# Half of the softmax shifts made by ScalarE as a bias, and a new order of the last steps, in a transformer block with mixture-of-experts

### What is the reference?

```python
q = (query @ Wq.T + bq).reshape(n, s, H, d).transpose(0, 2, 1, 3)
k = (key @ Wk.T + bk).reshape(n, t, H, d).transpose(0, 2, 1, 3)
v = (value @ Wv.T + bv).reshape(n, t, H, d).transpose(0, 2, 1, 3)
att = jnp.einsum('bhsd,bhtd->bhst', q, k) / jnp.sqrt(jnp.float32(d))
att = jnp.where(pad_mask == 0, jnp.float32(-1000000000.0), att)
att = jnp.where(subsq_mask == 0, jnp.float32(-1000000000.0), att)
prob = jax.nn.softmax(att, axis=-1)
out = jnp.einsum('bhst,bhtd->bhsd', prob, v)
...
logits = (xf @ Wr + br) / TAU
top_val, top_idx = jax.lax.top_k(logits, 2)
```

### Which lines change?

For the first half of a batch nothing changes: VectorE reduces and shifts, ScalarE takes one exponential of 128x1024. For the second half VectorE only reduces the maxima and scales them; ScalarE then takes eight exponentials of 128x128, one for each head, straight from PSUM, with the scaled negated maximum as bias. TensorE's next scores wait for the second exponential of the batch before, where they waited for its second shift. Around this, the steps of ScalarE and VectorE are put in another order: `cT` and `r` ahead of the first exponential, `ln1_apply` ahead of the second maximum, and in the last pair the choice of the second expert and the rank step later. The idle matmuls of a `spin` in the last pair go from four to one.

```diff
@@ -154,6 +154,8 @@
     fr = [ring_at + ((RING - 1) * SLOT_W + 2 * (W1S + W2S)) * 4]
     probT = put("probT", [P, 4, 4, P], f32, fr)
+    nmax1 = put("nmax1", [P, 2, 4], f32, fr)
+    nbias = put("nbias", [P, 2, 4], f32, fr)
     assert fr[0] <= ring_at + RING * SLOT_W * 4
     wk1 = [work_at[0]]
@@ -253,6 +255,7 @@
     scores_ready, shifted, maxed, exp_done, pt_ready, pt_copied, pv_done, normed = map(sem, (
         "scores_ready", "shifted", "maxed", "exp_done", "pt_ready", "pt_copied", "pv_done", "normed"))
+    max1_done, bias_of_max = sem("max1_done"), sem("bias_of_max")
     ot_copied, ot_ready = sem("ot_copied"), sem("ot_ready")
     added, idents_ready, setup_ready = sem("added"), sem("idents_ready"), sem("setup_ready")
     router_in = sem("router_in")
@@ -319,7 +322,7 @@
     def order(p, first, last):
         if last:
-            return ["n", "r", "l"]
+            return ["r", "n", "l"]
         if first:
             return AHEAD + PROJ + AHEAD
         todo = ["k0", "k1", "q0"] + (["n"] if batch_in(p) is not None else []) + ["q1", "v"]
@@ -563,7 +566,8 @@
             def scores(p, par, b):
                 if not (isinstance(p, int) and p == 0 and b == 0):
-                    pe.wait_ge(shifted, (p * 2 + b) * 2)
+                    pe.wait_ge(shifted, p * 2 + b)
+                    pe.wait_ge(exp_done, (p * 2 + b) * 2)
                 for j in range(4):
                     pe_.matmul(ps_s[:, j, :].rearrange("p (g t) -> p g t", g=4), ident_b[:, :],
                                mask_b[:, bass.ds(p * 2 + b, 1), :].broadcast_to([P, 4, P]), start=True, stop=False)
@@ -604,7 +608,7 @@
                     last = pe_.transpose(ps_o[:, g * P:(g + 1) * P], outT[:, g * P:(g + 1) * P], ident)
                 last.then_inc(ot_ready, 1)
-            SPIN = 4
+            SPIN = 1
             def spin(n, out=ps_o[:, 0:D]):
@@ -706,10 +710,10 @@
                 values(0, par, prev)
                 if tail:
                     put("cT", again=first)
+                put("r")
+                out_transposes(prev)
                 if last:
                     put("n")
-                put("r")
-                out_transposes(prev)
                 if tail:
                     put("xT", again=first)
                 put("l")
@@ -862,7 +866,8 @@
             x_group(0)
             prob_transposes(B - 1, 1)
             pe.wait_ge(converted, 1)
-            pe.wait_ge(shifted, UNITS)
+            pe.wait_ge(shifted, B)
+            pe.wait_ge(exp_done, UNITS)
             spin(SPIN, ps_s[:, 3, 0:D])
             prob_transposes(B - 1, 2)
             chunk_ups(0, 0, SH)
@@ -872,11 +877,12 @@
             chunk_ups(0, 2, SH)
             out_transposes(B - 1)
             chunk_ups(0, 3, SH)
+            pe.wait_ge(normed, B)
+            chunk_down(0, 0, SH)
             router("r", PAIRS - 1, PAIR_STEPS_END, 0)
-            chunk_down(0, 0, SH)
+            chunk_down(0, 1, SH)
             router("l", PAIRS - 1, PAIR_STEPS_END + 1, 1, PAIR_STEPS_END + 1)
             x_group(1)
-            chunk_down(0, 1, SH)
             pe.wait_ge(xb_free, PAIR_STEPS_END + 2)
             chunk_down(0, 2, SH)
             for g in range(1, FRONT_G):
@@ -989,10 +995,22 @@
                 sc.wait_ge(pv_done, batch * 4 + 4)
                 act.activation(outT[:, :], ps_o[:, :], ACT.Identity).then_inc(ot_copied, 1)
-            def exp(U, n):
-                sc.wait_ge(shifted, U + 1)
-                act.activation(prob[n % 2][:, :, :, :], prob[n % 2][:, :, :, :], ACT.Exp, scale=1.0 / HD ** 0.5)\
+            def exp_first(batch):
+                sc.wait_ge(shifted, batch + 1)
+                act.activation(prob[0][:, :, :, :], prob[0][:, :, :, :], ACT.Exp, scale=1.0 / HD ** 0.5)\
                     .then_inc(exp_done, 1)
+
+            def exp_second(batch, jj):
+
+                if jj == 0:
+                    sc.wait_ge(bias_of_max, batch + 1)
+                    if not (isinstance(batch, int) and batch == 0):
+                        sc.wait_ge(pt_ready, 4 * batch)
+                for g in range(4):
+                    last = act.activation(prob[1][:, jj, g, :], ps_s[:, 2 + jj, g * P:(g + 1) * P], ACT.Exp,
+                                          bias=nbias[:, jj, g:g + 1], scale=1.0 / HD ** 0.5)
+                if jj == 1:
+                    last.then_inc(exp_done, 1)
             def router(s, idx, bank):
                 if s == "r":
@@ -1034,9 +1052,10 @@
                     put("cT")
                     put("xT")
                     put("k0")
-                    exp(p * 4, 0)
+                    exp_first(p * 2)
                     put("k1")
-                    exp(p * 4 + 1, 1)
+                    exp_second(p * 2, 0)
+                    exp_second(p * 2, 1)
                     put("q0")
                     sc.wait_ge(masks_ready, 2)
                 else:
@@ -1059,11 +1079,12 @@
                 prob_copy(prev, 3)
                 put("v")
                 out_copy(prev)
-                exp(p * 4 + 2, 2)
                 put("cT", first)
                 put("r")
-                exp(p * 4 + 3, 3)
+                exp_first(p * 2 + 1)
                 put("xT", first)
+                exp_second(p * 2 + 1, 0)
+                exp_second(p * 2 + 1, 1)
             each_pair(sc, pair)
@@ -1307,22 +1328,29 @@
             ln1_stats(1)
             ln1_apply(1)
-            def softmax_shift(U, n, batch, between=None):
-
-                u = n % 2
+            def softmax_shift(batch, between=None):
+
                 ve.wait_ge(scores_ready, batch + 1)
-                src = ps_s[:, 2 * u:2 * u + 2, :].rearrange("p j (g t) -> p j g t", g=4)
-                if not (isinstance(U, int) and U == 0):
-                    ve.wait_ge(shifted, U)
+                src = ps_s[:, 0:2, :].rearrange("p j (g t) -> p j g t", g=4)
+                if not (isinstance(batch, int) and batch == 0):
+                    ve.wait_ge(shifted, batch)
                 vec.tensor_reduce(nmax[:, :, :], src, AX.X, ALU.max, negate=True).then_inc(maxed, 1)
                 if between:
                     between()
-                ve.wait_ge(maxed, U + 1)
-                if not (isinstance(U, int) and U < 2):
-                    ve.wait_ge(pt_ready, 2 * (U - 1))
-                vec.tensor_tensor(prob[n % 2][:, :, :, :], src,
+                ve.wait_ge(maxed, batch + 1)
+                if not (isinstance(batch, int) and batch == 0):
+                    ve.wait_ge(pt_ready, 4 * batch - 2)
+                vec.tensor_tensor(prob[0][:, :, :, :], src,
                                   nmax[:, :, :].rearrange("p j (g o) -> p j g o", o=1).broadcast_to([P, 2, 4, P]), ALU.add)\
                     .then_inc(shifted, 1)
+
+            def softmax_bias(batch):
+
+                ve.wait_ge(scores_ready, batch + 1)
+                vec.tensor_reduce(nmax1[:, :, :], ps_s[:, 2:4, :].rearrange("p j (g t) -> p j g t", g=4), AX.X, ALU.max,
+                                  negate=True).then_inc(max1_done, 1)
+                ve.wait_ge(max1_done, batch + 1)
+                vec.tensor_scalar(nbias[:, :, :], nmax1[:, :, :], 1.0 / HD ** 0.5, None, ALU.mult).then_inc(bias_of_max, 1)
             def norm(p, b):
@@ -1424,6 +1452,7 @@
             def rank_step(idx, bank, batch):
                 ve.wait_ge(xb_ready, idx + 1)
+                ve.wait_ge(xb_free, idx)
                 positions(step_bank[bank], batch).then_inc(xb_free, 1)
             def pair(p, par, first, last):
@@ -1442,11 +1471,12 @@
                     else:
                         step(s, 1 - par, idx, hi_index(s, p, first, again), bank)
-                softmax_shift(p * 4, 0, p * 2, (lambda: put("cT")) if first else None)
+                softmax_shift(p * 2, (lambda: put("cT")) if first else None)
                 if first:
                     put("xT")
                     ln1_stats(2)
-                softmax_shift(p * 4 + 1, 1, p * 2, lambda: put("k0"))
+                softmax_bias(p * 2)
+                put("k0")
                 put("k1")
                 if not first:
                     if further:
@@ -1460,24 +1490,28 @@
                     choose(0, 0)
                 if last:
                     choose(0, 1)
-                    choose(1, 1)
-
-                softmax_shift(p * 4 + 2, 2, p * 2 + 1)
-                if not first:
+
+                softmax_shift(p * 2 + 1)
+                if not first and not last:
                     ln2_apply(p - 1)
+                if further:
+                    ln1_apply(p + 2)
                 if isinstance(p, int) and p == PAIRS - 2:
                     ve.wait_ge(xb_free, index_of("n", p, first, last) + 1)
                     row_numbers(0)
-                softmax_shift(p * 4 + 3, 3, p * 2 + 1, lambda: put("q1"))
+                softmax_bias(p * 2 + 1)
+                put("q1")
                 if further:
                     put("cT", first)
-                    ln1_apply(p + 2)
```

(7 more changed lines are left out.)

### What does the profiler show before the change?

The page is one execution under the profiler, slowest core; times in us unless marked ns, Lnnn a source line. Parts: engine busy times, 40 slices in busy tenths (PEclk is TensorE's granted clock), DMA queues, the critical chain, the costliest instruction groups (busy, mean ns, idle before and its releaser), DMA issues.

```text
span 686.3 us, 15003 instructions
## 1 busy us (share of the span) xinstructions
PE 626.2 (91%) x4484; PEld 529.0 (77%) x4485; DVE 466.5 (68%) x1037; ACT 302.7 (44%) x677; POOL 349.5 (51%) x403
## 2 busy tenths in 40 slices
PE   7779889889899897878999999999999999999995
PEld 7558778768677787766788788878888788889995
DVE  7759768577783826756676667666766666765767
ACT  4346646565462342423344444444444444444332
POOL 3881001011016717794798398497889386000773
PEclk9989989898898988979999999999999999999998
DMA  9845551532832123443544535535645431100444
GB/s 282 308 173 197 216 196 48 214 129 103 313 125 94 38 93 101 154 147 112 172 168 132 169 136 170 168 122 176 220 142 173 144 112 58 40 28 24 115 134 122
DMA packets 47911, 98.97 MB, mean 144 GB/s; under 512 B 4736, under 2 KB 23808, under 8 KB 47872
## 3 DMA queue, kind: packets, MB, share of 16 engines
q1 hardware_dynamic: 36192, 50.40, 21.0%
q0 software_dynamic: 10976, 47.72, 20.8%
q10 hardware_dynamic: 704, 0.33, 0.2%
HBM read 57.15 MB, written 39.19 MB: 140 GB/s over the span
## 4 chain that ended last, share of the span: by engine, by line
PE 74%; DVE 12%; ACT 6%; issue 5%; POOL 2%; DMA 1%; DVEq 0%; ACTq 0%; SPq 0%; POOLq 0%
PE ps_s L788 25%; PE ps_o L821 9%; PE ps_o L822 4%; PE ps_t L585 4%; PE ps_s L750 4%; PE ps_t L798 3%; PE ps_s L573 3%; PE ps_t L514 2%; PE ps_x L514 2%; PE ps_s L568 2%; PE ps_o L595 2%; PE ps_x L612 1%; PE ps_s L798 1%; DVE x_all L1723 1%; PE ps_x L809 1%
## 5 line engine op out<-in xcount | busy, mean ns | idle before, releaser
L788 PE MATMUL ps_s<-ring,xTh 128*128 x516 | 152.9, 418 | 0.0
L1788 POOL TENSOR_TENSOR ring<-stage,ring 128x512 fp32r<-128x512 f32 x80 | 100.6, 1290 | 1.2
L821 PE MATMUL ps_o<-ring,hTh 128*128 x258 | 96.9, 413 | 4.5 <-DVE hTl L1616 4.5
L788 PEld LDWEIGHTS ps_s<-ring,xTh 128*128 128x128 f32 x516 | 89.0, 190 | 15.0 <-issue 0.3
L1607 DVE TENSOR_TENSOR ag<-ps_s,up_bias 128x512 f32<-128x512 f32 x129 | 88.8, 688 | 13.6 <-PE ps_s L788 11.2
L1776 POOL TENSOR_TENSOR ve<-mv,eps 128x2 f32<-128x2 f32 x16 | 4.0, 250 | 170.8 <-DVE mv L1349 157.3
L788 PE MATMUL ps_s<-ring,xTl 128*128 x258 | 80.9, 395 | 0.0
L985 ACT ACTIVATE probT<-ps_t 128x512 f32<-128x512 f32 x64 | 38.2, 598 | 82.2 <-PE ps_t L585 77.1
L822 PE MATMUL ps_o<-ring,hTl 128*128 x258 | 72.7, 282 | 0.0
L1098 ACT ACTIVATE ps_s<-ag 128x256 f32<-128x256 f32 x129 | 50.2, 389 | 44.1 <-DVE ag L1607 43.1
L1969 POOL DMA_INDIRECT gath<-rows_out,idx_out x32 | 32.3, 1009 | 67.2 <-DMA rows_out<-y_row 56.9
(11 more groups left out here) (274 smaller groups left out, 1430.7 us busy)
## 6 DMA issues: line engine op xcount, KB each, us to landing
rows_in<-y_row SPq DMA_DIRECT2D x8, 3328.0 KB, 12.5
stage<-in_w POOLq DMA_DIRECT2D x12, 1536.0 KB, 6.7
stage<-in_w POOLq DMA_DIRECT2D x12, 768.0 KB, 5.4
up_bias<-in_bias POOLq DMA_DIRECT2D x12, 768.0 KB, 4.6
xrow<-rows_in SPq DMA_DIRECT2D x43, 128.0 KB, 2.3
rows_out<-y_row SPq DMA_DIRECT2D x43, 128.0 KB, 1.7
cbuf<-in_ctx SPq DMA_DIRECT2D x8, 256.0 KB, 2.9
xn_all<-xn2p SPq DMA_DIRECT2D x8, 256.0 KB, 2.3
```

The lines of the kernel that those rows point to most:

```text
L788: last = pe_.matmul(ps_s[:, i, :], x[:, c, :], weights(place, off + c * 2 * HR + i * 2 * D, 2 * D), start=n == 0, stop=n == 5)
L821: pe_.matmul(ps_o[:, :], hTh[i][:, c, :], weights(place, a, 2 * D), start=i == 0 and c == 0, stop=False)
L1788: last = pool.tensor_tensor(lo_ap[:, c:c + PIECE], src[:, c:c + PIECE], hi_ap[:, c:c + PIECE].bitcast(f32), ALU.subtract)
```

### How fast was the old version?

| what | value |
|---|---|
| time, median of three runs | 685.15 us |
| the profiled execution's own time | 688.1 us |
| span in its trace | 686.3 us |
| TensorE busy | 626.2 us (91%) |
| VectorE busy | 466.5 us (68%) |
| ScalarE busy | 302.7 us (44%) |
| GpSimd busy | 349.5 us (51%) |
| chain that ended last | TensorE 74%, VectorE 12%, ScalarE 6% |
| 110 to 140 us (attention): busy TensorE, VectorE, ScalarE | 27.35, 21.77, 18.04 us |
| granted TensorE clock of 110 to 140 us, share of full speed | 0.89 |

### What was expected?

The prediction took TensorE to set the pace in the attention stage. Some 13 boundaries gave +26 us and fewer idle matmuls -6 us, for a forecast of 705 us, slower, 8 in 10 between 692 and 721.

### What happened to the run time?

Run time went up by 2.7%.

The kernel after takes 707.06 us (median of ten runs, 705.44 to 710.54), the kernel before 689.07 us beside it (684.73 to 692.35). The ratio is 1.0273, with a 95% interval of 1.0241 to 1.0304: slower by 2.4 to 3.0%.

The account below looks back on a forecast made before the run.

Parts of the forecast that it names:

- The wait at each boundary: Attention, before each batch's scores: new path through ScalarE 4.1 us against TensorE's 2.17, about 2.0 us a batch, +26 us.
- The signalling from the last exponential to the scores: Attention, path from values product to next scores: some 0.2 us of signalling within the 4.1 us.
- the second boundary: Attention, second boundary of a pair: cT and r copies come first, xT copy between exponentials; put at the same 2 us.
- one small exponential: ScalarE in attention: a 128x128 activation takes about 0.29 us by slope, eight about 2.3 us.
- The idle matmuls: Last pair, between transposes: one in place of four saves about 0.75 us at each of eight places, -6 us.
- The orders and the clock: Postponed choice in the last pair may help by about as much as new waits hurt the clock; no size given.
- the other side: Attention: small exponentials cheap or hidden, reordering saves 2 us a pair, with the 6 us about 667 us; faster 0.08.

### Why was the prediction right, and where it was not?

The forecast was 705 us, slower, 20 us over the 685.15 us of before. 707.06 us was measured, 18 us over the 689.07 us of the kernel before beside it (1.0273).

**The main cause.** The scores of a batch go into the PSUM banks of the batch before, and with the bias these banks come free only when ScalarE has made its exponentials. With the second half shifted on VectorE again, and the new orders and the single idle matmul kept, the kernel took 653.8 us (0.9557 of the time before); with the bias, 707.1 us. These 53 us have two parts. With idle matmuls in TensorE's waits, some 2.1 us for each batch, the granted clock of 50 to 200 us was 1.00 instead of 0.86 and the time 683.6 us (0.9899), though the scores waited for the same exponentials. In the traces the last scores of the attention begin at 248.7 us in the kernel after, at 227.7 us with the waits filled and at 193.3 us with the shift on VectorE: so of the time up to there 21 us are the clock that falls behind the waits, and 34 us, at the full clock, the waits themselves. (Behind the last scores the first and the third of these are alike, 459.5 and 459.4 us; the second was 6.8 us shorter there, at a higher clock, for a reason that was not tested.) That the kernel after is only 18 us slower than before, not 53, is due to the new orders together with the single idle matmul, which without the bias make it 4.4% faster.

**The wait at each boundary: right in size.** The step was: copy 0.6, exponential 1.0, eight small ones 2.3, signalling 0.2, against 2.17 us of TensorE's own work, so 2.0 us for each batch and 26 us for 13. The scores of the third batch began 1.1 us earlier than before, those of the fifteenth 26.4 us later: 27.4 us for twelve steps, 2.3 us each (24.6 us, or 2.0 each, in the trace with four idle matmuls, which has the same instructions up to there). At the first boundary of a pair the path is the one that was forecast: from the end of the values product to the scores it took 3.8 us instead of 4.1, and TensorE waited 1.7 us. The signalling from the last exponential to the scores, a guess in the sum, was 0.13 us. For the second boundary the forecast put the same 2.0 us without a sum. There TensorE waited 2.5 us for the exponentials, but 2.2 us that it had waited there before, for another copy, had shrunk to 0.6 us. In the middle of the attention the first half of a pair took 15.3 to 16.0 us instead of 13.5, the second 15.4 instead of 13.8. In the forecast one small exponential took 0.29 us and eight took eight times as long; one took 0.39 us, and eight, which overlap, 2.17 to 2.18 us, so two errors nearly cancel here.

The Trainium skill ("ScalarE: Activation LUTs", What ACT_TABLE_LOAD costs) gives an activation with a bias from memory 280 ns and 0.833 ns an element, and about 93 ns of overlap between neighbours; by that an estimate for the eight is 387 + 7 x 294 ns = 2.45 us. The trace has 0.39 us for one, which agrees, and 2.17 to 2.18 us for eight, so they overlap by more here, about 140 ns.

**The idle matmuls: right in size.** With one idle matmul between two transposes of the last pair in place of four, the step gave back 6 us. With four put back alone the kernel took 711.9 us, 4.9 us more by the medians and some 10 us more by the ratios (1.0416 against 1.0273). In the traces one gains 4.1 us in the last pair and loses 1.3 us behind it.

**The orders and the clock: the step that failed.** The forecast said that the postponed choice in the last pair "may help by about as much as the new waits hurt the clock", and so put both at nothing; it bounded the other side at 667 us by 2 us a pair and the 6 us. Neither was worked out. A pair of the kernel before took 27.3 us, with the new orders but without the bias 23.1 us: 1.3 us less in its second half, where the wait at the pair's end fell from 2.2 to 0.6 us, and 2.9 us less in the first half because the clock no longer fell behind that wait (1.00 instead of 0.53). So the orders alone went below the bound, to 653.8 us. The forecast came out right because it compared with the kernel before, in which the low clock was already there once a pair: the new waits took back what the orders would have won of it. That the two terms left out nearly cancel was assumed and not worked out; so far the agreement is luck. In the kernel before with the bias alone, in the old orders and with four idle matmuls, the time was 707.8 us (1.0250), about the same as with all changes.

**The clock itself.** In the kernel after, TensorE stood still for about 2.5 us ahead of the scores at 110.34 us, and the next stretch ran at 0.50, the lower level of 1.2 GHz; the wait of 1.7 us ahead of the scores at 126.32 us was followed by a stretch at 1.00, 2.4 GHz (the lines are us, busy us and instructions of the engines, granted clock, DMA share, GB/s):

```profile
110.40:113.90 3.50, 3.50 (x36) 2.11 (x36) 0.00 (x0) 0.00 (x0) 0.00 (x0) 0.50 1.04 398
126.40:128.30 1.90, 1.90 (x36) 1.20 (x36) 0.88 (x2) 0.69 (x2) 1.51 (x3) 1.00 0.00 0
```

The same 36 matmul instructions of the scores take nearly twice the time in the first line. The Trainium skill ("TensorE: Matmul & The Clock Gate", What's actually happening) says that the array has these two clocks and that how busy it was chooses between them; the run with the idle matmuls agrees, as its clock stayed at 1.00 (0.86 without).

### What carries over to other kernels?

Before work moves to a less busy engine, ask which buffer that engine now holds, and what its last read stands behind in its own order: VectorE lost 13.9 us of work here and TensorE gained a wait for each batch. A reader of a single-buffered PSUM bank belongs as early as it can be in its engine's order, in as few instructions as it can be: putting the small exponentials first, or making them one, brought back 26 or 27 us each, of which 6 to 7 us came behind the last scores of the attention. (One activation needs one maximum for all eight heads. In exact arithmetic the softmax stays as it is; what it does to a head whose own maximum lies far below the common one was not tried.) When two changes come together, run each alone: here a gain of 4.4% lay hidden under a loss of 7.5%.

### What had not been expected of the hardware

The price of a TensorE wait is not only its length. A short wait can cost a second time through the clock (2.5 us was followed by 0.50, 1.7 us by 1.00): the same first half of a pair took 10.6 or 13.5 us with the shift on VectorE, and 11.4 or 14.4 us in one and the same run with the one bias for eight heads, 2.9 us apart each time. And filling the waits with matmuls of zeros, which do not shorten them, made the kernel 23.5 us faster by the medians, 21 us of it in the attention by the traces.
